# Chunk 0 of the input products in fp32, and chunk 1 in passes

## The diff under test

The three tiles of chunk 0 are multiplied directly from the fp32 x and w, unscaled, one product per half of the features: tile 0 ahead of the sum of w's peaks, tiles 1 and 2 behind it. This takes the place of their three fp16 products and of the zero products between the sums; the warm-up falls from 11 zero products to 9. Chunk 0 is still split into parts, for the small products. On ScalarE the sum of chunk 1 (which gives its scale) comes ahead of w_hi. Chunk 1's four tiles go pass by pass: all high x high, then all high x low, then all low x high. The small weights follow chunk 1 instead of tile 3, the small products follow tile 9 instead of tile 8. ScalarE's copy of the small weights moves from ahead of r_hi to behind r_hi of tile 1; DVE's peak of the small weights moves from behind r_lo of tile 0 to behind that of tile 1, their split and the low part of chunk 3 from behind tile 1 to behind tile 2.

```diff
@@ -48,13 +48,11 @@
 EPS_VAR = 1e-5
 CUT = (0, 3, 7, 11, 16)
 NC = len(CUT) - 1
-SMALL_AFTER = 3
-S6_AFTER = 8
+S6_AFTER = 9
 COLS_AFTER = 5
 EXPO_AFTER = 7
 ROW_AFTER = 11
-WARM = 11
-BRIDGE = (2, 4)
+WARM = 9
 LEAD = 8
 TAIL = 7
 GCN_BESIDE = {0: 2, 2: 3}
@@ -378,22 +376,22 @@
                 nc.scalar.activation(x_lo[:, cols(c)], x_t[:, cols(c)], ACT.Abs,
                                      accum_out=peaks_x[:, c:c + 1]).then_inc(peak_x_done[c], 1)
 
+            sum_of_x(1)
             act.wait_ge(scale_w_set, 1)
             for k in range(KT):
                 nc.scalar.activation(w_hi[:, k, :], w_f[:, k, :], ACT.Copy,
                                      scale=scale_w[:, 0:1]).then_inc(wh_done, 1)
-            sum_of_x(1)
             x_high(1)
             sum_of_x(3)
             x_high(2)
-            act.wait_ge(v_done, 1)
-            nc.scalar.copy(w6[:, :, 4:6], v_cols.rearrange("p (k c) -> p k c", k=KT)).then_inc(v_copied, 1)
-
-            act.wait_ge(r_down_set, 1)
+
+            act.wait_ge(r_down_set, 2)
             for t in range(JT):
                 act.wait_ge(r_done, t + 1)
                 nc.scalar.activation(halves(r_hi, t), r_bank(t), ACT.Copy, scale=down(t)).then_inc(rh_done, 1)
                 if t == 1:
+                    act.wait_ge(v_done, 1)
+                    nc.scalar.copy(w6[:, :, 4:6], v_cols.rearrange("p (k c) -> p k c", k=KT)).then_inc(v_copied, 1)
                     x_high(3)
                 if t == COLS_AFTER + 1:
                     act.wait_ge(rscale_set, 1)
@@ -548,10 +546,6 @@
                 dve.wait_ge(top_x_done[c], 1)
                 scale_of(scale_x[:, c:c + 1], top_x[:, c:c + 1]).then_inc(scale_x_set[c], 1)
 
-            def scale_of_sum(scale, top):
-
-                return nc.vector.reciprocal(scale, top)
-
             def w_low(k):
                 dve.wait_ge(wh_done, k + 1)
                 nc.vector.scalar_tensor_tensor(out=w_lo[:, k, :], in0=w_f[:, k, :], scalar=scale_w[:, 0:1],
@@ -559,30 +553,33 @@
                                                op1=ALU.subtract).then_inc(w_split, 1)
 
             peak_of_x(0)
+            dve.wait_ge(top_x_done[0], 1)
+            nc.vector.reciprocal(scale_x[:, 0:1], sum_x).then_inc(scale_x_set[0], 1)
             dve.wait_ge(w_loaded, 16)
             nc.vector.tensor_reduce(peaks_w[:, 0:1], w_f[:], AX.XY, ALU.max,
                                     apply_absolute_value=True).then_inc(peak_w_done, 1)
-            dve.wait_ge(top_x_done[0], 1)
-            scale_of_sum(scale_x[:, 0:1], sum_x).then_inc(scale_x_set[0], 1)
-            dve.wait_ge(top_w_done, 1)
-            scale_of_sum(scale_w[:, 0:1], sum_w).then_inc(scale_w_set, 1)
             dve.wait_ge(scale_x_set[0], 1)
             nc.vector.tensor_scalar(x_hi[:, cols(0)], x_t[:, cols(0)], scale_x[:, 0:1], None,
                                     ALU.mult).then_inc(xh_done[0], 1)
+            dve.wait_ge(top_w_done, 1)
+            nc.vector.reciprocal(scale_w[:, 0:1], sum_w).then_inc(scale_w_set, 1)
+            nc.vector.tensor_scalar(top_x[:, 0:1], sum_x, XTOP, None, ALU.mult).then_inc(sums_kept, 1)
+            nc.vector.tensor_scalar(top_w[:, 0:1], sum_w, XTOP, None, ALU.mult).then_inc(sums_kept, 1)
+            x_low(0)
+            scale_of_x(1)
+            dve.wait_ge(scale_w_set, 1)
             w_low(0)
             w_low(1)
-            x_low(0)
-            scale_of_x(1)
             peak_of_x(2)
-            nc.vector.tensor_scalar(top_x[:, 0:1], sum_x, XTOP, None, ALU.mult)
-            nc.vector.tensor_scalar(top_w[:, 0:1], sum_w, XTOP, None, ALU.mult).then_inc(sums_kept, 1)
-            dve.wait_ge(sums_kept, 1)
             x_low(1)
             scale_of_x(2)
             scale_of_x(3)
+            dve.wait_ge(sums_kept, 2)
             link(nc.vector.tensor_reduce(top_x[:, NC:NC + 1], top_x[:, 0:NC], AX.X, ALU.max))
             link(scale_of(scale_x[:, NC:NC + 1], top_x[:, NC:NC + 1]))
-            nc.vector.tensor_scalar(r_down[:], top_x[:, 0:NC], scale_x[:, NC:NC + 1], RDOWN / XTOP, ALU.mult,
+            nc.vector.tensor_scalar(r_down[:, 1:NC], top_x[:, 1:NC], scale_x[:, NC:NC + 1], RDOWN / XTOP, ALU.mult,
+                                    ALU.mult).then_inc(r_down_set, 1)
+            nc.vector.tensor_scalar(r_down[:, 0:1], scale_w[:, 0:1], scale_x[:, NC:NC + 1], RDOWN, ALU.mult,
                                     ALU.mult).then_inc(r_down_set, 1)
             x_low(2)
 
@@ -639,9 +636,9 @@
                 nc.vector.scalar_tensor_tensor(
                     out=halves(r_lo, t), in0=r_bank(t), scalar=down(t),
                     in1=halves(r_hi, t), op0=ALU.mult, op1=ALU.subtract).then_inc(rl_done, 1)
-                if t == 0:
+                if t == 1:
                     small_peak()
-                if t == 1:
+                if t == 2:
                     small_split()
                     x_low(3)
                 if t == COLS_AFTER:
@@ -839,11 +836,22 @@
             pe.wait_ge(peak_x_done[0], 1)
             nc.tensor.matmul(sum_x, ones[:], peaks_x[:, 0:1], start=False, stop=True,
                              skip_group_check=True).then_inc(top_x_done[0], 1)
-            zeros(BRIDGE[0])
+
+            def raw_product(t):
+
+                for k in range(KT):
+                    ins = nc.tensor.matmul(r_banks[t][:], x_t[:, feats(k, t)], w_f[:, k, :], start=(k == 0),
+                                           stop=(k == KT - 1))
+                ins.then_inc(r_done, 1)
+
+            pe.wait_ge(x_loaded[0], 16)
+            pe.wait_ge(w_loaded, 16)
+            raw_product(0)
             pe.wait_ge(peak_w_done, 1)
             nc.tensor.matmul(sum_w, ones[:], peaks_w[:, 0:1], start=False, stop=True,
                              skip_group_check=True).then_inc(top_w_done, 1)
-            zeros(BRIDGE[1])
+            for t in range(1, CUT[1]):
+                raw_product(t)
 
             def small_weights():
                 pe.wait_ge(v_loaded, 16 * 3)
@@ -858,9 +866,9 @@
 
                 xx, ww = ((x_hi, w_hi), (x_hi, w_lo), (x_lo, w_hi))[i]
                 for k in range(KT):
-                    if t == 0 and i == 0:
+                    if t == CUT[1] and i == 0:
                         pe.wait_ge(wh_done, k + 1)
-                    if t == 0 and i == 1:
+                    if t == CUT[1] and i == 1:
                         pe.wait_ge(w_split, k + 1)
                     ins = nc.tensor.matmul(r_banks[t % len(r_banks)][:], xx[:, feats(k, t)], ww[:, k, :],
                                            start=(i == 0 and k == 0), stop=(i == 2 and k == KT - 1))
@@ -877,28 +885,26 @@
                 return ins
 
 
-            pe.wait_ge(xh_done[0], 1)
+            pe.wait_ge(sums_kept, 2)
+            pe.wait_ge(xh_done[1], 1)
             for i in range(3):
                 if i == 2:
-                    pe.wait_ge(xl_done, 1)
-                for t in range(CUT[1]):
+                    pe.wait_ge(xl_done, 2)
+                for t in range(CUT[1], CUT[2]):
                     ins = x_product(t, i)
                     if i == 2:
                         ins.then_inc(r_done, 1)
-            for t in range(CUT[1], JT):
+            small_weights()
+            for t in range(CUT[2], JT):
                 if t >= len(r_banks):
                     pe.wait_ge(rl_done, t - len(r_banks) + 1)
                 if t in CUT:
                     pe.wait_ge(xh_done[chunk(t)], 1)
-                if t == CUT[1]:
-                    pe.wait_ge(sums_kept, 1)
                 x_product(t, 0)
                 x_product(t, 1)
                 if t in CUT:
                     pe.wait_ge(xl_done, chunk(t) + 1)
                 x_product(t, 2).then_inc(r_done, 1)
-                if t == SMALL_AFTER:
-                    small_weights()
                 if t == S6_AFTER:
 
                     pe.wait_ge(v_copied, 1)
```

## The program it belongs to

```python
h = x @ W_sa
s_left, s_right = h @ a_sa[0, :Hd], h @ a_sa[0, Hd:]
e = where(adj != 0, exp(-leaky_relu(s_left[:, None] + s_right[None, :], 0.01)), 0)
x_a = (e / (sum(e, axis=1, keepdims=True) + 1e-5)) @ h
x_b = adj @ (x @ W_gcnb) + b_gcnb
attn_a = sigmoid(concat([adj @ x, x], axis=1) @ Wa.T + ba)
attn_b = sigmoid(concat([adj @ x, x], axis=1) @ Wb.T + bb)
out = layernorm(x + sigmoid(attn_a * x_a + attn_b * x_b))
```

## Baseline

| what | us |
|---|---|
| time, median of three | 182.39 (182.08 to 182.45) |
| the profiled execution | 182.42, span 180.3 |
| TensorE busy in the span | 172.0 (95%) |
| DVE busy / ScalarE busy | 144.5 / 118.2 |
| first row product starts, TensorE | 8.87 |
| small weights on TensorE (L852) | 14.85, for 0.95 |
| row tile 3 to row tile 6 end | about 15.0 to 19.5 |
| small products start, TensorE | 22.13 |
| last row product ends, first product with adj starts | 32.93 |
| one r_lo on DVE (L639), mean | 0.744 |

### Its profile

How to read it: one execution, slowest core, us unless ns; L and a number is a source line. 1 busy time by engine, 2 the same in 40 slices (tenths; PEclk the granted TensorE clock), 3 DMA queues, 4 the chain that set the end, 5 groups by cost and what they waited for, 6 DMA issues and landing times.

```text
span 180.3 us, 4067 instructions
## 1 busy us (share of the span) xinstructions
PE 172.0 (95%) x1474; PEld 139.7 (77%) x1474; DVE 144.5 (80%) x307; ACT 118.2 (66%) x205; POOL 19.1 (11%) x32
## 2 busy tenths in 40 slices
PE   7999999999999999999999999999999999999950
PEld 2545564788888888888888888888888888888840
DVE  1799999599996743979978769799593979999783
ACT  2268737599955629489359793990996859727340
POOL 0041200212211200000130000004000000040111
PEclk9999999999999999999999999999999999999996
DMA  5969960699999986600003000000200000003001
GB/s 145 395 161 177 154 123 2 230 174 213 214 212 217 212 170 200 269 0 2 4 0 120 0 0 0 0 0 0 106 10 0 0 4 2 0 0 122 28 30 58
DMA packets 5646, 16.92 MB, mean 94 GB/s; under 512 B 1264, under 2 KB 2048, under 8 KB 5504
## 3 DMA queue, kind: packets, MB, share of 16 engines
q0 software_dynamic: 2304, 8.39, 24.5%
q1 hardware_dynamic: 3328, 8.34, 12.9%
HBM read 23.01 MB, written 2.11 MB: 139 GB/s over the span
## 4 chain that ended last, share of the span: by engine, by line
PE 89%; DVE 5%; issue 2%; ACT 2%; POOL 1%; POOLq 0%; DVEq 0%
PE gcn L928 15%; PE gcn L930 15%; PE att L944 15%; PE att L938 15%; PE att L940 15%; PE att L865 6%; PE gcn L865 3%; PE gcn L832 3%; ACT w_hi L383 1%; DVE x_parts L528 1%; DVE peaks_x L539 1%; ACT x_parts L378 1%; DVE x_t L697 1%; DVE stats L708 0%; DVE x_parts L704 0%
## 5 line engine op out<-in xcount | busy, mean ns | idle before, releaser
L938 PE MATMUL att<-r_hi,f_hi 128*128 128x257 f16 x256 | 61.6, 273 | 0.0
L940 PE MATMUL att<-r_lo,f_hi 128*128 128x256 f16 x256 | 61.5, 272 | 0.0
L928 PE MATMUL gcn<-r_hi,adj 128*128 128x258 f16 x256 | 60.0, 273 | 0.0
L930 PE MATMUL gcn<-r_lo,adj 128*128 128x258 f16 x256 | 59.8, 272 | 0.0
L502 DVE SCALAR_TENSOR_TENSOR f<-f,cap,adj 128x512 f32<-128x512 f32 x64 | 45.1, 747 | 18.2 <-ACT f L354 16.4
L944 PE MATMUL att<-r_hi,f_lo 128*128 128x257 f16 x256 | 44.9, 273 | 0.0
L354 ACT ACTIVATE f<-sl_wide,expo_b 128x512 f32<-128x512 f32 (+1 forms) x64 | 42.5, 714 | 1.1 <-DMA sl_wide<-sl_dram 1.1
L511 DVE TENSOR_TENSOR f_lo<-f,f_hi 128x1024 f16<-128x1024 f32 x32 | 39.0, 1221 | 3.2 <-ACT f_hi L361 2.5
L361 ACT CAST f_hi<-f 128x1024 f16<-128x1024 f32 x32 | 33.1, 1035 | 9.9 <-PE att L944 5.5
L944 PEld LDWEIGHTS att<-r_hi,f_lo 128*128 128x128 f16 x256 | 24.9, 97 | 3.5 <-DVE f_lo L511 0.3
L930 PEld LDWEIGHTS gcn<-r_lo,adj 128*128 128x128 f16 (+1 forms) x256 | 25.0, 98 | 3.3
(11 more groups left out here) (117 smaller groups left out, 143.3 us busy)
## 6 DMA issues: line engine op xcount, KB each, us to landing
adj<-in_adjT POOLq DMA_DIRECT2D x16, 512.0 KB, 6.9
x_r<-in_xrows SPq DMA_DIRECT2D x1, 2048.0 KB, 7.8
out_dram<-x_r SPq DMA_DIRECT2D x3, 512.0 KB, 2.7
x_t<-in_xT SPq DMA_DIRECT2D x2, 512.0 KB, 6.3
sl_wide<-sl_dram SPq DMA_DIRECT2D x1, 768.0 KB, 5.1
x_t<-in_xT SPq DMA_DIRECT2D x1, 640.0 KB, 7.8
w_f<-in_w SPq DMA_DIRECT2D x1, 512.0 KB, 4.9
out_dram<-x_r SPq DMA_DIRECT2D x4, 128.0 KB, 1.8
```

What stands on the lines that cost most here:

```text
L928: nc.tensor.matmul(gcn[it][:, 0:GC], a, r_hi[:, jt, G0:RC], start=(jt == 0), stop=False, skip_group_check=True)
L930: return nc.tensor.matmul(gcn[it][:, 0:GC], a, r_lo[:, jt, G0:RC], start=False, stop=(jt == JT - 1), skip_group_check=True)
L938: nc.tensor.matmul(att[it][:, 0:HC], f, r_hi[:, jt, 0:HC], start=(jt == 0), stop=False, skip_group_check=True)
L940: nc.tensor.matmul(att[it][:, 0:D], f, r_lo[:, jt, 0:D], start=False, stop=False, skip_group_check=True)
```

## Timing with the edit

Run time went up by 0.55%.

The kernel became slower. The median of 20 executions is 184.01 us (182.42 to 186.42), against 182.39 us before; the ratio is 1.0055, 95% interval 1.0033 to 1.0078, which is 183.4 us by 182.39 us before. The median lies 0.1 us above the range of the prediction, the ratio's 183.4 us inside it.

The account below looks back on a forecast made before the run. TensorE was taken to bound the kernel, with DVE nearly as full. A 1.5 us gain from chunk 0's early start and a 1.6 us stall cancel, low clock adds 0.1: 182.6 us predicted, range 181.7 to 183.9.

Parts of the forecast that it names:

- The early start: Chunk 0 starts at 6.11 us instead of 8.87; work through the small weights ends near 18.0 instead of 19.5: 1.5 us gained.
- near 11.8: Predicted end of chunk 0 on TensorE, in us, after six fp32 products (5.2 us) with w's sum between.
- The wait ahead of the small products: TensorE has 3.85 us of tiles against a 5.5 us chain, stalls about 1.6 us, starts small products near 23.5.
- A little low clock at the first fp32 tile adds 0.1: Start of chunk 0 on TensorE: a clock briefly low at the first fp32 tile was to cost 0.1 us.
- strongest way to a slower time: Fewer warm-up products leave half clock through the first fp32 tile, doubling its 1.7 us: about 184.2 us; slower had chance 0.36.
- Gain and stall cancel: At the small products: they begin near 23.5 us, against 23.41 before for equal work, so the 1.5 us gained is given back.
- The premise under the whole sum: TensorE is never idle from 15.6 us until the last slices, so the first 33 us' gain or loss reaches the end whole.

## Review

### Why the predicted time was too low

The prediction was 182.6 us, no measurable change: 1.5 us gained by starting chunk 0 early in fp32, and the same given back at a wait of TensorE for the low part of chunk 3. That sum held where the clock was full. The main cause of the measured slowdown is TensorE's clock behind that wait, which the sum put at nothing: in 13 of the 20 executions, by their mean granted clock, it fell to half. With eleven warm-up products, so that the first fp32 tile ran at full clock, the kernel still took 184.05 us in the median, with the drop; with zero products in the wait as well it took 182.79 us, without it, which is 1.0023 of before. The change as it is took 184.01 us.

- **The early start, predicted to bring 1.5 us: right.** fp32 was estimated at 0.86 us per product of 512 columns; at full clock four records, two products, took 1.72 us. With the clock kept full in both places the end of chunk 0, predicted at 11.8 us, was measured at 11.94; the small weights were to end near 18.0 and ended at 17.92. (The first fp32 product started at 6.32 us there, behind the sum of x's peaks, and not at 6.11, when w lands; the prediction's "near 11.8" is 0.2 us more than its terms give, which made up for that.)
- **The wait ahead of the small products, predicted to give it back: right.** The chain through ScalarE and DVE that ends with the low part of chunk 3 was put at 5.5 us behind the small weights, and the start of the small products near 23.5 us. With eleven warm-up products alone they started at 23.39 us, behind a wait of 1.26 us (1.6 predicted; 0.22 us more were spent waiting for a bank ahead of tile 9). With chunk 3's parts taken ahead of the small weights on ScalarE and DVE the wait was gone, and the kernel took 181.28 us, 1.5 us under the 182.79 us that it takes with the wait and a full clock.
- **"A little low clock at the first fp32 tile adds 0.1": wrong in size.** In some executions the whole of tile 0 ran at half clock, a record every 0.85 us instead of 0.43. With zero products in the wait, so that nothing else disturbed the clock, an execution with this took 185.0 us, and one with eleven warm-up products besides took 182.71: 2.3 us, of which 1.8 us were there when the products with adj began (34.81 against 33.02 us) and 0.5 us came later. The prediction had this as its strongest way to a slower time, at 184.2 us, with fewer warm-up products as the reason. With eleven of them the sixteen executions of two kernels took 182.47 to 184.42 us; with nine and the wait filled, five of six took 184.84 to 185.17. That 184.2 us lies next to the measured 184.01 us is luck: the executions near 184 us have the drop behind the wait, and an execution with the slow tile 0 alone takes 185.
- **"Gain and stall cancel", the wait priced at its own length: this step failed.** TensorE stands idle for 1.3 us and then runs the small products, of 12 and 6 columns; behind them its clock fell to 0.50 for over 3 us (26.95 to 30.30 us in the changed kernel's profile), and row products of 0.21 us took twice that. Of the 20 executions of the kernel 13 show it in a mean granted clock of 0.981 to 0.984. With tile 0 at full clock it makes 184.14 us out of 182.71, that is 1.4 us. Six zero products in the wait, with the small products no earlier, took it away in all sixteen executions of two kernels, with nine and with eleven warm-up products. Before the change the same small products ran from 22.13 us without an idle stretch ahead of them, and the clock stayed full. Whether the wait alone would do it, without the small products behind it, no run shows.

The premise under the whole sum, that what the first 33 us lose or gain reaches the end, held to 0.3 us in four of the five changed kernels that were profiled; where only the wait was filled, 1.9 us lost by the first product with adj became 2.6 us at the end.

The change therefore costs about nothing when neither fault strikes (182.42 to 182.90 us in seven of its executions), about 1.7 us with the drop (nine), and about 3.7 us with both (the four longest, of which the profiled one shows both). The middle group was not profiled; that it is the drop alone is read from its clock and from its times, which are those of the kernel with eleven warm-up products. No execution took between 182.90 and 183.91 us, so the ratio's 183.4 us is a mean between two groups, and that it lies inside the predicted range is luck as well.

The Trainium skill's page "TensorE: Matmul & The Clock Gate" (Part 1, What's actually happening) says that "the default state is throttled, and activity releases the throttle". This case's traces agree: the zero products run 0.43 us apart from 1.34 us on, and 0.21 us apart once the clock is up. The same page (HAM oscillation) tells how waits in mid-kernel, there for DMA, throttle TensorE again and make the products behind them slow; the trace agrees, with 0.50 granted from 26.95 to 30.30 us. The waits of the page's example are longer than the one here: 1.26 us of idle, with the small products behind it, were enough in 13 of 20 executions.

### What to carry to other kernels

A wait on the engine that bounds the kernel costs its own length and perhaps the clock behind it: here 1.3 us of idle, followed by small products, cost another 1.4 us in most executions. Ask of every new stall on TensorE what runs on either side. When real products take the place of warm-up products, they also take over the risk of the low clock: 1.8 us for one fp32 tile here. When one engine's gain meets a chain of two others, look for the order on those two first: here two moved lines, one on ScalarE and one on DVE, took the wait away, and the kernel took 181.28 us, 1.1 us less than before the change.

### What was not expected of the hardware

- Whether the clock is up for the first fp32 tile, and whether it falls behind the stall, differs from execution to execution of one kernel: 182.42 to 186.42 us. Of the three profiled executions with nine warm-up products two ran the first tile in 3.72 and 3.76 us and one, with chunk 3's parts moved ahead, in 1.96 us. A single time of such a kernel says little.
- The granted clock of the windows reads 1.00 from 6.00 to 8.84 us in the profiled execution of the kernel after, while records of tile 0 are issued 0.85 us apart, twice the 0.43 us of tile 1. At the start of an execution the spacing of products tells the clock, and the column doesn't.
- Two more warm-up products delayed next to nothing: the first fp32 product started at 6.19 and 6.32 us in two executions with eleven, and with nine at 6.29 us where the clock was low and at 6.08 us where it was up.
